# Expert products of a mixture of experts in a vision tower: matmuls as wide as an expert has rows

**Trace summary.** One profiled execution on the slowest core, in us unless ns is written; L12 is line 12 of the kernel. 1 busy time (PEld: TensorE's weight loads), 2 busy tenths in 40 slices (PEclk: granted clock), 3 DMA queues, 4 the chain that ended last, 5 costly groups with the idle time before them and its releaser, 6 DMA issues.

```text
span 395.5 us, 9026 instructions
## 1 busy us (share of the span) xinstructions
PE 364.3 (92%) x3456; PEld 316.1 (80%) x3456; DVE 229.5 (58%) x769; ACT 164.9 (42%) x402; POOL 189.0 (48%) x103
## 2 busy tenths in 40 slices
PE   4999999999888999999998997899999689999985
PEld 3788888888678999899996686688888588889872
DVE  1742254344354455565556933667878677787776
ACT  1144444242415333344433136677772334444340
POOL 0011930202219499898985058001134517798843
PEclk9999999999898999999999599699999799999998
DMA  8999900000002878878813910000000157898624
GB/s 303 405 406 437 384 4 1 28 0 28 0 2 71 324 274 313 312 259 294 338 32 97 380 46 0 2 0 2 2 28 28 53 170 235 307 285 286 211 59 121
DMA packets 15875, 64.54 MB, mean 163 GB/s; under 512 B 2912, under 2 KB 8032, under 8 KB 11104
## 3 DMA queue, kind: packets, MB, share of 16 engines
q1 hardware_dynamic: 14304, 59.88, 41.3%
q0 software_dynamic: 1536, 4.20, 3.4%
HBM read 54.70 MB, written 9.37 MB: 162 GB/s over the span
## 4 chain that ended last, share of the span: by engine, by line
PE 77%; DVE 10%; ACT 5%; DMA 3%; POOL 3%; issue 2%; SPq 0%; DVEq 0%; POOLq 0%
PE ps L876 11%; PE ps L878 9%; PE ps L877 9%; PE ps L532 8%; PE ps L590 4%; PE ps L539 4%; PE ps L1321 4%; PE ps L567 4%; PE ps L1519 3%; PE ps L1333 3%; PE ps L1309 3%; PE ps L1186 2%; PE ps L551 2%; DMA wslot<-blob_dram 2%; POOL area_q L1083 2%
## 5 line engine op out<-in xcount | busy, mean ns | idle before, releaser
L876 PE MATMUL ps<-xeT,wslot 128*128 128x160 bf16 x384 | 83.6, 239 | 7.9 <-DVE xeT L946 4.8
L877 PE MATMUL ps<-xeT,wslot 128*128 128x160 bf16 x384 | 83.3, 238 | 0.0
L1083 POOL TENSOR_TENSOR area_q<-wslot 128x4096 bf16<-128x4096 f32 x8 | 56.1, 7013 | 25.4 <-DMA wslot<-blob_dram 25.4
L1089 POOL TENSOR_TENSOR area_w<-wslot 128x2048 bf16<-128x2048 f32 x16 | 57.6, 3602 | 6.5 <-DMA wslot<-blob_dram 6.5
L878 PE MATMUL ps<-xeT,area_q 128*128 128x160 bf16 x256 | 54.4, 236 | 0.0
L876 PE MATMUL ps<-hid,wslot 128*128 128x160 bf16 x256 | 53.7, 233 | 0.0
L877 PE MATMUL ps<-hid,wslot 128*128 128x160 bf16 x256 | 53.6, 233 | 0.0
L878 PE MATMUL ps<-hid,area_w 128*128 128x160 bf16 x256 | 53.5, 233 | 0.0
L876 PEld LDWEIGHTS ps<-xeT,wslot 128*128 128x128 bf16 x384 | 38.5, 100 | 12.3 <-DVE xeT L946 4.5
L964 DVE TENSOR_TENSOR ps<-act_g,ps 128x160 f32<-128x160 f32 x64 | 21.0, 329 | 38.6 <-ACT act_g L922 38.6
L1083 POOL TENSOR_TENSOR area_w<-wslot 128x2048 bf16<-128x2048 f32 x8 | 28.8, 3600 | 27.8 <-DVE xn L264 16.6
(11 more groups left out here) (193 smaller groups left out, 802.7 us busy)
## 6 DMA issues: line engine op xcount, KB each, us to landing
wslot<-blob_dram SPq DMA_DIRECT2D x24, 1024.0 KB, 6.9
wslot<-blob_dram SPq DMA_DIRECT2D x8, 2048.0 KB, 7.9
slots_dram<-hid SPq DMA_DIRECT2D x8, 544.0 KB, 12.0
xe<-slots_dram SPq DMA_DIRECT2D x14, 128.0 KB, 4.8
slots_dram<-ye SPq DMA_DIRECT2D x14, 128.0 KB, 5.0
area_x<-x_dram SPq DMA_DIRECT2D x4, 384.0 KB, 5.5
area_w<-wq_dram SPq DMA_DIRECT2D x1, 1024.0 KB, 8.4
area_w<-wk_dram SPq DMA_DIRECT2D x1, 1024.0 KB, 10.4
```

Source lines behind the costliest of these rows:

```text
L876: nc.tensor.matmul(out, w_high[:, s, high_at:high_at + P], x_high, start=first, stop=False)
L877: nc.tensor.matmul(out, w_high[:, s, high_at:high_at + P], x_low, start=False, stop=False)
L1083: nc.gpsimd.tensor_tensor(w_low1[L][:, s, :], wslot[:, s, 0:SECOND[L]], w_high[:, s, 0:SECOND[L]], ALU.subtract).then_inc(main[L].low1_rea ...
L1089: nc.gpsimd.tensor_tensor(w_low2[:, s, :], wslot[:, s, o:o + KF * D], w_high[:, s, o:o + KF * D], ALU.subtract).then_inc(main[L].low2_read ...
```

**Reference program.**

```
# layer 0: gated experts
g = x @ w1[e];  u = x @ w3[e]
eo = (silu(g) * u) @ w2[e]
out = sum over the token's two experts of eo * softmax weight
# layer 1: normalised rows, one product, GELU
a = gelu(layernorm(x, ln_w[e], ln_b[e]) @ fc1_w[e] + fc1_b[e])
y = a @ fc2_w[e] + fc2_b[e]
out = sum over the token's two experts of y * softmax weight * alpha[e]
```

| layer | rows of experts 0 to 7 |
|---|---|
| 0 | 124, 127, 129, 150, 111, 140, 118, 125 |
| 1 | 154, 115, 148, 147, 110, 128, 96, 126 |

**Patch.** Before expert 1 to 7 of each layer TensorE's sequencer loads that expert's number of rows, held between 96 and 160, into a shape register. The matmuls of the expert take the number of columns of their moving operand and of their output from that register. Expert 0 keeps 160 columns. The numbers come from a new VectorE instruction, which clamps the counts in PSUM and writes them to `cols` in SBUF. Nothing else changes: VectorE, ScalarE, the transposes, the loads and the stores work on 160 columns as before.

```
+LEAST = 96
...
+        cols = sb("cols", [P, 2 * E], I32)
...
+        def cols_dve(layer):
+            nc.vector.tensor_scalar(cols[:, layer * E:(layer + 1) * E], COUNT[layer], float(LEAST), float(CAP),
+                                    ALU.max, ALU.min).then_inc(cnt_ready[layer], 1)
...
-        def product_parts(out, s, high_at, low, low_at, x_high, x_low, first, last):
+        width = nc.tensor.shape_register(0)
+
+        def cols_pe(pe, L, e):
+            filled_slots = pe.value_load(cols[0:1, bass.ds(L * E + e, 1)], min_val=LEAST, max_val=CAP)
+            pe.move_shape([width], [[(1, filled_slots)]])
+
+        def product_parts(out, s, high_at, low, low_at, x_high, x_low, first, last, narrow):
+            if narrow:
+                out, x_high, x_low = (a.shape_from_register(width) for a in (out, x_high, x_low))
             nc.tensor.matmul(out, w_high[:, s, high_at:high_at + P], x_high, start=first, stop=False)
...
-            split_first_pe(pe, m, 0, 0, before=False)
+            split_first_pe(pe, m, 0, 0, before=False, narrow=False)
             next_rows(1, 32)
             pe.wait_ge(T_taken[ROUTE_NORM[L]], NT + 1)
-            split_second_pe(pe, m, 0, 0)
+            split_second_pe(pe, m, 0, 0, narrow=False)
+            pe.wait_ge(cnt_ready[L], 2)
+            cols_pe(pe, L, 1)
             with pe.Fori(0, E // 2 - 1) as it:
                 split_first_pe(pe, m, 2 * it + 1, 1)
                 next_rows(0, 32 * it + 32)
                 split_second_pe(pe, m, 2 * it + 1, 1)
+                cols_pe(pe, L, 2 * it + 2)
                 split_first_pe(pe, m, 2 * it + 2, 0)
                 next_rows(1, 32 * it + 64)
                 split_second_pe(pe, m, 2 * it + 2, 0)
+                cols_pe(pe, L, 2 * it + 3)
...
             rows_of(0, first_rows)
+            cols_dve(L)
             split_hidden_dve(dve, m, 0)
```

More of the change, by code:

```diff
@@ L880, in build, with split_first_pe @@
         BEHIND = 2
-        def split_first_pe(pe, m, n, s, before=True):
+        def split_first_pe(pe, m, n, s, before=True, narrow=True):
             R, L = m.rows, m.layer
@@ L894, in split_first_pe, with split_second_pe @@
                         mm = product_parts(ps[:, 1 + f % 4, j * R:(j + 1) * R], s, o, w_low1[L], o,
-                                           x_parts[:, s, 0, k, :], x_parts[:, s, 1, k, :], k == 0, k == KD - 1)
+                                           x_parts[:, s, 0, k, :], x_parts[:, s, 1, k, :], k == 0, k == KD - 1,
+                                           narrow)
                 mm.then_inc(m.gu_full, 1)
-        def split_second_pe(pe, m, n, s):
+        def split_second_pe(pe, m, n, s, narrow=True):
             R, L = m.rows, m.layer
@@ L906, in split_second_pe @@
                     mm = product_parts(ps[:, (5, 7)[d], 0:R], s, SECOND[L] + o, w_low2, o,
-                                       h_parts[:, f, 0, :], h_parts[:, f, 1, :], f == 0, f == KF - 1)
+                                       h_parts[:, f, 0, :], h_parts[:, f, 1, :], f == 0, f == KF - 1, narrow)
                 mm.then_inc(m.y_full, 1)
```

**Estimate beforehand.** TensorE's streamed columns were taken to bound the expert stages, with GpSimd and loads close behind. Layer 0's 6.1 us plus layer 1's 5.5 made 11.6 us off the profiled 397.23: 385.6, stated as 386 us, range 381 to 415.

**Effect.** The edit saved 1.6% of the run time.

The changed kernel took 390.32 us (median of ten runs, 386.99 to 393.12), the kernel before 396.89 us beside it (ten runs). The ratio is 0.9839, 95% interval 0.9796 to 0.9882: 1.6% faster, 4.3 us above the forecast of 386. The profiled execution took 389.95 us, with a span of 388.3 us against 395.5.

A forecast was written before the change was run, and what follows sets the result against it.

The forecast's parts named there:

- The chain of loads, GpSimd and first products: Layer 0 up to expert 7: this loop sets its start, 197.9 instead of 201.95, 4.0 us gained.
- Rival B: Every narrow matmul: register shapes cost issue time, slower; 408 us at 76 ns a pair, 430 at 89; chance 0.27.
- C: Narrow matmuls: no change, pairs stay at 62 to 70 ns by issue cost or weight load; 393 to 399 us; chance 0.13.
- E: Narrow pairs in a stream run slower than their columns, whatever the register; 403 us, or 417 by 81 ns; chance 0.02.
- expert 6's rows: Layer 1: its second product shortens by 1.3 us, but VectorE's rows are ready only 1.0 us early; 0.3 us lost.
- expert 7's own: Layer 1's last expert: 1.0 us saved by its columns, handed on only as the gathers allow, counted as 0.25.
- D: Layer 1: half the gain, each of six count loads drains TensorE's queue, 1.1 us each; 392 us; chance 0.12.
- Case A: The forecast itself: narrow matmuls run at their columns' pace; 386 us, own range 381 to 390; chance 0.46.

The follow-up runs named there:

- 64-column run: Changed kernel with every narrow expert streaming 64 columns, rows beyond 64 left out of the products: one run of 377.53 us.
- 160-wide register run: Changed kernel with every count clamped to 160, so all matmuls stream 160 columns but by the shape register: ratio 1.0025 to the kernel before.
- early load: Changed kernel with the count loaded ahead of the second product, only the shape register written behind it: ratio 0.9728 to the kernel before.
- the early load and the flag moved: Changed kernel with the early count load and VectorE's overflow flag load put ahead of the last expert's hidden rows: ratio 0.9762 to before.
- unread matmuls: 18 matmuls nobody reads after each layer's last expert's rows: on the changed kernel 0.9707 of before; with early load and flag moved 0.9763, 388.18 us.

**Why it came out as it did.**

**Layer 0: as forecast.** The chain of loads, GpSimd and first products gave expert 7's start at 197.9, measured 197.60, and 6.1 us for the layer, measured 6.25 (4.5 up to expert 7's start behind the first expert matmul and 1.7 from there, where I had 4.0 and 2.1). The 64-column run shows the reason to be the right one.

**The pace of narrow matmuls: as taken.** 55 ns for 125 columns; 69.2 with a register at 160; 29.4 at 64. Rival B and C fall with the 160-wide register run, E with these paces: layer 0's expert 7 still takes 3.04 us for the 47 gaps of its second product, 64.7 ns each, but these are gaps of 55 ns and two stalls of 0.21 and 0.34 us. The Trainium skill's page "TensorE: Matmul & The Clock Gate", section "Back-to-back issue gap", has about 81 ns for such a stream at 128 columns. The measured 56 ns at 128 columns (layer 1's expert 5, 2.64 us for 47 gaps) decides against it here, and for the section's isolated gap, N/2.4 + 2.5 ns. The same page of the Trainium skill, section "Wait — 56ns, not 53.3ns?", has 62 ns per matmul for decoding by the sequencer's program. Matmuls with a register's shape are not held to that: 29.4 ns at 64 columns.

**Layer 1's columns: right, with a little too much taken off.** The forecast had 6.5 us for 72 matmuls an expert, less 0.6 for expert 6's rows and for loads, 5.9 us, and 1.0 for expert 7's own. Without the loads of the counts the stage shrank by 6.95 us, of which expert 7's own is 0.7. That a first product keeps only about half of its columns' time holds: expert 1's fell from 4.18 to 3.78 us, 0.40 of the 0.90 us by the columns. Of the 6.95 the gathers keep 1.07 us once they end last, by the tail of 12.37 against 11.30. I had named that limit and priced it at 0.75 (1.0 less the 0.25 that I counted); the size was near.

**The register load: the term that was mis-sized, part one.** I took the lead of 0.9 us and a cost of "about 0.8 us" for the load, so that the lead covers it, and counted 0.1 us for each of six loads, 0.6 us. The lead was right (about 1.0 us). The chain was not: it lasts about 1.3 us inside the loop and 1.7 us over the branch, as behind the load (0.30) stand two register steps, one of 0.15, the shape's move, the loop's branch (0.24) and the wait of the next product. The six loads cost 2.4 us, four times the term, where D had 6. D's mechanism, a queue that must run empty, is not the reason: the early load takes the cost away with the write of the shape register still in its place.

**The tail: part two, and a step that I did not have.** I let the tail grow by 0.75 us, what the gathers would keep of expert 7's 1.0. Instead it grew by 3.80 us, and the gathers were not what ended last. 0.64 us are VectorE's register load, which had been covered by the last transposes; that a cover was gone I should have asked for VectorE as I did for the gathers. 3.2 us are the half clock, which I had listed only for the expert stages, as something that would show me wrong, and had priced at nothing. That it goes with the wait and not with the width is what the count of profiles says: with a short wait (1.19 us or less) it came in none of four with a narrow layer 1 and none of three wide ones, with a long wait (1.46 us or more) in five of six narrow ones and in the one wide one. It is not a rule without exception, as the run with only layer 1 narrow shows, and what it costs in the median stays open: with the early load and the flag moved the time fell by 0.7% (0.9762 against 0.9833), but the early load alone had 0.9728 [0.9611, 0.9845] on another chip, so the flag's share is not separated, and the intervals of 0.9762 and 0.9833 overlap; and where the wait was added no difference was measured.

**The sum.** Forecast 11.6 us on the profiled execution, measured 7.2. In layer 1's stage 1.8 us are missing (6.3 forecast with all of expert 7's 1.0, 4.53 measured), which is what the register loads cost above their term. In the tail 3.05 us are missing (0.75 longer by the forecast, 3.80 measured), and 0.4 came back from layer 0 and the stages between. Case A had the right mechanism for the matmuls, and 390.3 us lies just above its own range because of these two terms. It lies nearer to D's 392, but not by D's sum: that had over 6 us for the loads and nothing in the tail.

**The best version of these:** early load and flag moved ahead, 386.84 us against 389.67 for the changed kernel and 0.9762 of before. That it beats the kernel before is shown. Against the changed kernel the profiles show 2.2 us less in layer 1's stage (63.41 against 65.62), but the intervals of the times overlap. The unread matmuls brought nothing beside it.

**What to carry to other kernels.**

When work is taken off the engine that bounds, list what stood hidden beside it at each hand-over, register loads of every engine among it: here two such loads took back 3 of 13 us that the columns had promised, and both waits went away when the loads were issued earlier, though of VectorE's nothing came back in time once the gathers ended last. A lead of a fixed number of queued instructions shrinks in time when the instructions get shorter. And look at the stage behind the one that you shorten, with its clock: in the profile of the changed kernel a wait that grew by 0.64 us was followed by 3.2 us of half clock.

**What the runs showed of the hardware.**

- A matmul whose width comes from a shape register runs at the pace of a plain one: 69.2 ns at 160 columns, 55 at 125, 29.4 at 64, each with its own weight load.
- On TensorE's sequencer a load from SBUF into a register takes 0.30 us, the step behind it 0.15, the write of the shape register 0.06, a taken branch of a hardware loop 0.21 to 0.25.
- The granted clock fell to half after TensorE's waits of 1.46 to 1.91 us in the tail in six of seven profiled executions, at once or up to four groups later. In the stages that no edit touched, the half clock's place moved from one execution to the next, and their length differed by up to 4.6 us.
